# Overlapping the stages of a sandwich transformer kernel: filling inner attention beside its predecessors, and moving the feed forward's layer norm into inner attention

**Trace summary.** One profiled execution on the slowest core, in us unless ns is written; L12 is line 12 of the kernel. 1 busy time (PEld: TensorE's weight loads), 2 busy tenths in 40 slices (PEclk: granted clock), 3 DMA queues, 4 the chain that ended last, 5 costly groups with the idle time before them and its releaser, 6 DMA issues.

```text
span 2328.3 us, 37998 instructions; the slowest of 8 cores (2314.9 to 2328.3 us)
## 1 busy us (share of the span) xinstructions
PE 2032.1 (87%) x14544; PEld 984.2 (42%) x14544; DVE 1068.0 (46%) x1971; ACT 839.4 (36%) x1313; POOL 841.2 (36%) x945
## 2 busy tenths in 40 slices
PE   3799999996689997499999999689996499999998
PEld 1345555543244443244444443244543244444443
DVE  1355555552487786321332111487776311333334
ACT  1356556654355554311121100355554211122211
POOL 3556666563776662100100000776662100101101
PEclk8899999998799999599999999799998699999999
DMA  9400000014700000245304450700000255305723
GB/s 172 130 10 20 19 19 20 19 30 90 129 8 8 9 4 10 46 73 80 69 10 73 73 85 10 121 8 8 9 4 10 46 77 81 63 28 107 156 60 105
DMA packets 78876, 122.24 MB, mean 53 GB/s; under 512 B 5788, under 2 KB 55580, under 8 KB 78704
## 3 DMA queue, kind: packets, MB, share of 16 engines
q0 software_dynamic: 62320, 81.22, 21.6%
q1 hardware_dynamic: 16384, 38.60, 5.2%
HBM read 167.47 MB, written 16.78 MB: 79 GB/s over the span
## 4 chain that ended last, share of the span: by engine, by line
PE 64%; DVE 17%; POOL 8%; DMA 4%; issue 3%; ACT 3%; DVEq 0%; POOLq 0%; ACTq 0%; SPq 0%
PE pJ L685 7%; PE pJ L902 6%; PE pX L902 6%; PE pJ L827 4%; DVE cols L1171 4%; PE pJ L886 3%; PE pJ L887 3%; PE pS L886 3%; PE tbf L887 3%; PE tr L886 3%; PE pX L886 3%; PE pS L887 3%; PE pX L887 3%; POOL cols L438 2%; DMA h2B<-x_sb 2%
## 5 line engine op out<-in xcount | busy, mean ns | idle before, releaser
L420 POOL DMA_DIRECT2D w1bf<-w1p x44 | 39.6, 900 | 578.2 <-PE tbf L887 504.3
L1009 ACT ACTIVATE i_pt<-pX 128x768 bf16<-128x768 f32 (+2 forms) x232 | 159.1, 686 | 244.5 <-PE pX L782 232.9
L1171 DVE TENSOR_REDUCE cols<-pS 128x2 f32<-128x768 f32 (+2 forms) x232 | 185.0, 797 | 89.3 <-PE pS L756 85.8
L1301 DVE SCALAR_TENSOR_TENSOR geglu<-pX,b1a_sb,gelu 128x512 bf16<-128x512 f32 x88 | 62.0, 746 | 262.4 <-PE pX L887 262.4
L1118 DVE TENSOR_REDUCE cols<-pS 128x2 f32<-128x768 f32 (+2 forms) x128 | 115.1, 899 | 136.9 <-PE pS L618 122.7
L902 PE MATMUL pJ<-w2bf,geglu 128*128 128x512 bf16 x704 | 159.8, 380 | 1.8 <-DVE x_sb L1315 1.8
L902 PE MATMUL pX<-w2bf,geglu 128*128 128x512 bf16 x704 | 159.8, 380 | 0.0
L886 PE MATMUL pJ<-ln2T,w1bf 128*128 128x512 bf16 x352 | 138.2, 392 | 8.0 <-DVE ln2T L1271 4.3
L1071 ACT ACTIVATE gelu<-pS,b1g_sb 128x512 f32<-128x512 f32 (+1 forms) x88 | 55.7, 683 | 243.3 <-PE pS L887 243.3
L887 PE MATMUL pJ<-ln2T,w1bf 128*128 128x512 bf16 x352 | 138.0, 392 | 0.0
L1301 DVE SCALAR_TENSOR_TENSOR geglu<-tr,b1a_sb,gelu 128x512 bf16<-128x512 f32 (+1 forms) x44 | 33.0, 750 | 221.2 <-PE tbf L887 221.2
(11 more groups left out here) (196 smaller groups left out, 4295.9 us busy)
## 6 DMA issues: line engine op xcount, KB each, us to landing
w1bf<-w1p POOLq DMA_DIRECT2D x40, 1024.0 KB, 8.2
w2bf<-w POOLq DMA_DIRECT2D x2, 5376.0 KB, 39.3
x_scratch<-x_sb SPq DMA_DIRECT2D x16, 512.0 KB, 2.6
x1b<-x_scratch SPq DMA_DIRECT2D x16, 512.0 KB, 4.9
h2B<-x_sb POOLq DMA_DIRECT2D x32, 254.0 KB, 2.6
out<-x_sb SPq DMA_DIRECT2D x15, 512.0 KB, 3.0
i_wqkv<-wqkv POOLq DMA_DIRECT2D x2, 3072.0 KB, 23.9
x_sb<-x SPq DMA_DIRECT2D x1, 4096.0 KB, 17.9
```

Of the source, the lines that this page charges most:

```text
L1009: act.activation(bass.AP(IB[e // NT].pt[n % 3], 0, [[768, 128], [384, 2], [1, w]]), bass.AP(pX, 0, [[1024, 128], [512, 2], [1, w]]), AF.Ex ...
L1171: dve.tensor_reduce(i_mxp[e % 2][u % 2][:, u // 2 * 2:u // 2 * 2 + 2], bass.AP(pS, 0, [[1024, 128], [512, 2], [1, w]]), AX.X, ALU.max)._wa ...
L1301: dve.scalar_tensor_tensor(gg[0:ow, ht * 1024 + half * 512:ht * 1024 + half * 512 + 512], HB[ht % 2][2 + half][0:ow, :], b1a[l][0:ow, ht:h ...
```

**Starting point.**

| | us |
|---|---|
| median of 3 runs (lowest to highest) | 2327.98 (2326.76 to 2328.99) |
| profiled execution, its own time | 2330.09 |
| its span on the slowest core (all cores 2314.9 to 2328.3) | 2328.3 |
| TensorE (PE) busy | 2032.1 (87%) |
| VectorE (DVE) busy | 1068.0 (46%) |
| ScalarE (ACT) busy | 839.4 (36%) |
| GpSimd (POOL) busy | 841.2 (36%) |

**Computes.**

```python
x = x + _layernorm(_L0_attn_ref(_layernorm(x), ...))   # outer: 16 heads of 64, window 256, rms-normed q and k
x = x + _layernorm(_L0_ffn_ref(_layernorm(x), ...))    # inner model: two layers of the kind below
# _L0_ffn_ref, one layer:
def _layer(x, wqkv, qs, ksc, wo, lg, lb, w1, b1, w2, b2):
    h = shift_token(x)              # the second 512 channels come from the token before
    q, k, v = jnp.split(h @ wqkv, 3, axis=-1)      # 8 heads of 64
    q = l2norm(q) * qs
    k = l2norm(k) * ksc
    q, k = rotary_xpos(q, k)
    o = local_attention(q, k, v)    # window 512
    x = x + o @ wo
    h = shift_token(x)
    mu = h.mean(-1, keepdims=True)
    var = h.var(-1, keepdims=True)
    h = (h - mu) / jnp.sqrt(var + 1e-05) * lg + lb
    h = h @ w1 + b1                 # 1024 -> 2 * 2730
    a, g = jnp.split(h, 2, axis=-1)
    h = a * jax.nn.gelu(g, approximate=False)
    return x + h @ w2 + b2          # 2730 -> 1024
```

**Change tried.** Three pairs of stages overlap. The inner attention of layer 0 starts three iterations early: its iterations -3 to 0 are interleaved, phase by phase, with the outer attention's iterations 14 to 17. The inner attention of layer 1 has its iterations -3 to -1 interleaved, three phases at a time, with the `w2` sums of tiles 4 to 7 of layer 0's second half, which use one pair of banks in place of two there. The layer norm of a feed forward's first eight tiles moves into inner attention's own iterations: DVE takes the statistics, POOL the root (its existing `rsqrt`, three instructions), ACT scales both halves, TensorE transposes on the bank that inner attention's transposes take turns on (`HTURNS`), ACT evicts. The same functions, with both halves on ACT, serve the second half. The shifted copies `h2B` are issued by SyncE in place of POOL. `w1`'s first two groups load during inner attention; `w2` loads in row blocks during the first half instead of before inner attention. Buffers get other addresses, two sets for the feed forward, and `geglu` is laid out by tile, so its producer writes four runs of 128 columns. Turns on PSUM banks are counted over the merged order.

The core of the diff (addresses, and the same wrapping of loops on the other engines, are left out):

```diff
+    def w2_bank(l, tc, ii, n):
+        return pP[2 + n if (l, tc) == (0, 1) else 2 * (ii % 2) + n]
...
+    LN_IT = {i: i + 3 if i < 4 else i + 5 for i in range(8)}
+    HTURNS = {(7 + 6 * g + f // 2, 2 + 3 * (f % 2)): (g, f) for g in range(2) for f in range(4)}
+    AHEAD = NT + 1
+    def beside(ii, n):
+        g = 2 * (ii - 4) + n
+        return [(-3 + k // 8, k % 8) for k in range(3 * g, 3 * g + 3)] if g >= 0 else []
...
+    for it in ITS:
+        for p in range(8):
+            if p in TURNS and ok(it + TURNS[p][1]):
+                key = TURNS[p][0], it + TURNS[p][1]
+                take_turn(("outer",) + key, turned[key])
+            k, half, d = MAIN[p]
+            if ok(it + d):
+                take_pj(("outer", k, half, it + d), (oA_pj, pj_no[k, half, it + d] + 1))
+            if it >= AHEAD - 3:
+                order_inner(0, it - AHEAD, p)
+    for l in range(2):
+        for it in range(-3 if l else 1, NT + 2):
+            for p in range(8):
+                order_inner(l, it, p)
...
+        def shift(l, i):
+            dst = FB[l].h2B[i % 2]
+            sp.wait_ge(iV_x, 2 * (l * NT + i + 1))
+            if i >= 2:
+                sp.wait_ge(fA_ln, l * NT + i - 1)
+            sp.dma_start(dst[1:128, :], x_sb[0:127, i * D + 512:i * D + 1024]).then_inc(D_h2B[i % 2], 16)
+            if i:
+                sp.dma_start(dst[0:1, :],
+                             x_sb[127:128, (i - 1) * D + 512:(i - 1) * D + 1024]).then_inc(D_h2B[i % 2], 16)
...
+                first_rot(1)
+            for it in ITS:
+                if ok(it + 4) and it + 4 > (1 if l else 2):
+                    load_rot(l, it + 4)
+                for i in range(8):
+                    if LN_IT[i] == it + 1:
+                        shift(l, i)
+            for i in range(8, NT):
+                shift(l, i)
...
-        def shift(i, dst, signal):
-            pool.dma_start(dst[1:128, :], x_sb[0:127, i * D + 512:i * D + 1024]).then_inc(signal, 16)
-            if i:
-                pool.dma_start(dst[0:1, :],
-                               x_sb[127:128, (i - 1) * D + 512:(i - 1) * D + 1024]).then_inc(signal, 16)
-        def shift_ffn(l, i):
-            if i >= 2:
-                pool.wait_ge(fA_ln, l * NT + i - 1)
-            shift(i, h2B[i % 2], D_h2B[i % 2])
...
+        def ln_root(l, i):
+            e = l * NT + i
+            if e >= 2:
+                pool.wait_ge(fA_ln, e - 1)
+            rsqrt(f_mv[e % 2], f_rs[e % 2], f_nm[e % 2], fV_mv, e + 1, fG_rs)
...
+        def load_w2(l, a, z):
+            w2 = FB[l].w2
+            for k in range(a, z):
+                n = min(128, HID - k * 128)
+                pool.dma_start(w2[0:n, k * D:(k + 1) * D], dram[f"w2_{l}"][k * 128:k * 128 + n, :]).then_inc(D_w2, 16)
+            if z == NHT:
+                pool.dma_start(w2[HID_LAST:HID_LAST + 1, (NHT - 1) * D:NHT * D], dram[f"b2_{l}"]).then_inc(D_w2, 16)
...
+        def norm_turn(l, g, f):
+            pe.wait_ge(*turn_before["h", l, g, f])
+            if f == 0:
+                pe.wait_ge(fA_ln, l * NT + 4 * g + 4)
+            for jj in range(2):
+                for t in range(4):
+                    o = t * D + (2 * f + jj) * 128
+                    last = pe.transpose(tbf[:, (jj * 4 + t) * 128:(jj * 4 + t) * 128 + 128], FB[l].ln4[:, o:o + 128], id16[:])
+            last.then_inc(iP_T, 1)
...
                         turn_ln(2 * c + 3, 2 * (ii - 6) + 1)
+                    if woven:
+                        for it, p in beside(ii, n):
+                            inner_step(1, it, p)
...
+        for it in ITS:
+            for p in range(8):
+                outer_step(it, p)
+                if (it, p) == (AHEAD - 3, 0):
+                    pe.wait_ge(D_const2, 16 * NCONST2)
+                if it >= AHEAD - 3:
+                    inner_step(0, it - AHEAD, p)
         for l in range(2):
-            inner(l)
+            for it in range(1 - l, NT + 2):
+                for p in range(8):
...
             pe.wait_ge(iV_x, 2 * NT * (l + 1))
-            for k in range(2):
-                for f in range(4):
-                    turn_ln(4 * l + k, f)
             for tc in range(2):
...
-        def ln_group(l, G):
-            for k in range(5):
-                if k < 4:
-                    e = 4 * G + k
-                    act.wait_ge(fV_var, e + 1)
-                    act.activation(f_std[e % 2], f_mv[e % 2][:, 1:2], AF.Sqrt, bias=c_eps, scale=1.0).then_inc(fA_std, 1)
-                if k:
-                    e = 4 * G + k - 1
-                    act.wait_ge(fV_nr, e + 1)
-                    act.activation(ln4[:, (k - 1) * D + 512:k * D], h2B[e % 2][:], AF.Identity,
-                                   bias=f_nmr[e % 2], scale=f_rstd[e % 2]).then_inc(fA_ln, 1)
-        def ln_evict(l, G, f):
-            act.wait_ge(fP_T, 4 * G + f + 1)
+        def ln_tile(l, i):
+            e, B = l * NT + i, FB[l]
+            o = i % 4 * D
+            act.activation(B.ln4[:, o:o + 512], xt(i)[:, 0:512], AF.Identity, bias=f_nm[e % 2],
+                           scale=f_rs[e % 2])._wait_ge(fG_rs, e + 1)
+            act.activation(B.ln4[:, o + 512:o + D], B.h2B[e % 2][:], AF.Identity, bias=f_nm[e % 2],
+                           scale=f_rs[e % 2]).then_inc(fA_ln, 1)
+        def ln_out(l, G, f, bank, ready, n, done):
             for jj in range(2):
                 j = 2 * f + jj
-                last = act.activation(ln2T[:, j * 1024 + G % 2 * 512:j * 1024 + G % 2 * 512 + 512],
-                                      TB[1][:, jj * 512:jj * 512 + 512], AF.Identity,
-                                      bias=lnb[l][:, j:j + 1], scale=lng[l][:, j:j + 1])
...
+            if p in (0, 3, 4, 6) and ok(it + ITURNS[p][1]):
+                inner_turned(ITURNS[p][0], L + it + ITURNS[p][1])
+            if (it, p) in HTURNS:
...
+                inner_exponent(L + t, u)
+            if p == 7:
+                for i in range(8):
+                    if LN_IT[i] == it:
+                        ln_tile(l, i)
...
+        def ln_stats(l, i, n):
+            e, B = l * NT + i, FB[l]
+            p = e % 2
+            if n == 0:
+                if e >= 2:
+                    dve.wait_ge(fV_mv, e - 1)
+                if i == 0:
+                    dve.memset(B.h2B[0][0:1, :], 0.0).then_inc(fV_z, 1)
+                own.mark(dve.bn_stats(f_st[p][:, 0:6], xt(i)[:, 0:512])._wait_ge(iV_x, 2 * (e + 1)))
+                return
+            if i == 0:
+                dve.wait_ge(fV_z, l + 1)
+            own.mark(dve.bn_stats(f_st[p][:, 6:12], B.h2B[p][:])._wait_ge(D_h2B[p], 16 * shifts(l, i)))
+            if e >= 2:
+                dve.wait_ge(fG_rs, e - 1)
+            dve.bn_aggr(f_mv[p], f_st[p])._wait_ge(V_self, own.n).then_inc(fV_mv, 1)
...
-        def ln_group(l, G):
-            def stats(k):
-                e = 4 * G + k
-                p, i = e % 2, e % NT
-                if e >= 2:
-                    dve.wait_ge(fV_var, e - 1)
-                if i == 0:
-                    dve.memset(h2B[0][0:1, :], 0.0).then_inc(fV_z, 1)
-                    dve.wait_ge(fV_z, l + 1)
-                own.mark(dve.bn_stats(f_st[p][:, 0:6], xt(i)[:, 0:512]))
-                dve.wait_ge(D_h2B[p], 16 * shifts(l, i))
-                own.mark(dve.bn_stats(f_st[p][:, 6:12], h2B[p][:]))
-                own.wait()
-                if e >= 2:
-                    dve.wait_ge(fA_ln, e - 1)
-                dve.bn_aggr(f_mv[p], f_st[p]).then_inc(fV_var, 1)
-            stats(0)
...
-                                             HB[ht % 2][2 + half][0:ow, :], b1a[l][0:ow, ht:ht + 1],
-                                             gl[half][0:ow, :], ALU.add, ALU.mult).then_inc(fV_gg, 1)
+                    out = B.gg[0:ow, half * 4 * NHT * 128:(half + 1) * 4 * NHT * 128].rearrange(
+                        "p (t k) -> p t k", t=4)[:, :, ht * 128:ht * 128 + 128]
+                    dve.scalar_tensor_tensor(out, HB[ht % 2][2 + half][0:ow, :].rearrange("p (t k) -> p t k", t=4),
+                                             b1a[l][0:ow, ht:ht + 1],
+                                             B.gl[half][0:ow, :].rearrange("p (t k) -> p t k", t=4),
+                                             ALU.add, ALU.mult).then_inc(fV_gg, 1)
...
                     dve.wait_ge(fP_2, 16 * c + 2 * ii + n + 1)
                     dve.tensor_add(xt(i)[:, n * 512:n * 512 + 512], xt(i)[:, n * 512:n * 512 + 512],
-                                   pP[2 * (ii % 2) + n][:]).then_inc(fV_x, 1)
+                                   w2_bank(l, tc, ii, n)).then_inc(fV_x, 1)
+                    if (l, tc) == (0, 1):
+                        for it, p in beside(ii, n):
+                            inner_step(1, it, p)
                     if l and tc:
...
+        for it in ITS:
+            for p in range(8):
+                outer_step(it, p)
+                if it >= AHEAD - 3:
+                    inner_step(0, it - AHEAD, p)
...
```

(282 more changed lines are left out.)

414 lines of the change are left out of this document (156 added, 258 removed).

**After the run.** The kernel now needs 3.9% less time.

The changed kernel takes 2238.9 us (median), against 2328.2 us for the kernel before on the same chip: a ratio of 0.9614, 95% interval 0.9595 to 0.9633, so 89 us less. The sum of the prediction had 139 us, its forecast 133.

What follows compares the result with a forecast made beforehand. Where the change acts, no engine was taken to bound the kernel, but chains of single instructions across engines. Gains of 37 + 78 + 24 = 139 us give 2189 us; 6 us more make 2195 us, range 2160 to 2240 us.

Steps and rivals of the forecast that it cites:

- Drain and fill share one stretch: Outer attention's drain (56 us) and first inner attention's fill (58 us), 114 us together, would share 77 us: 37 us gained.
- The layer norm's stretches vanish: Layer norm ahead of each feed forward, 55 us: would nearly vanish, about 50 us gained in each of two layers.
- lengthen inner attention by 11 us: Statistics and transposes of 8 tiles, moved into inner attention, would lengthen it by 11 us: 39 us left per layer.
- Three iterations of the second fill go beside the sums: Second inner attention's fill, 58 us: three of four iterations, about 40 us, go beside sums; matmuls, 16 us, stay: 24 gained.
- The second half's statistics, taken as free: In the feed forwards, statistics and roots of the second half were taken to cost nothing.
- the 6 us allowed for streams that block each other in order: Added to the sum's 2189 us for in-order streams that block each other: 6 us, giving 2195 us.

**Why the prediction came 44 us short.**

The kernel became 89 us faster, and the main cause is the layer norm's place. Before, a chain of single instructions across VectorE, ScalarE, TensorE and copies stood between inner attention's last output projection and the first `w1` matmul, 52.5 and 53.2 us in the two layers; now this stretch is 4.7 and 4.8 us. With this part alone (without the two overlaps of fills, with the slow copies mended, and with the loads and layouts that go with it) the kernel took 2225 us, 103 us less than before, and these two stretches are 96 of the 105 us between the traces.

The forecast was 2195 us, in a range of 2160 to 2240 us; the measured 2239 us lies 1 us inside its upper end. That is luck: the three gains of the sum came out near or above their forecast, 148 us in the slowest cores' traces for 139, and a cost that it had not priced took 62 us of them back. Point by point:

- *Drain and fill share one stretch, 37 us.* The mechanism was right: the traces differ by 35 us there (31 us in the medians of the eight cores), and with this overlap undone the kernel took 30 us more. The stretch was taken at the sum of TensorE's busy time plus a little; it came out a little longer, since the filling tile still waits for single steps: at 577 to 619 us TensorE is busy 30 of 42 us at a granted clock of 0.83, and the other 12 us are five kinds of wait of 5 us or less each.
- *The layer norm's stretches vanish, 50 us each, and lengthen inner attention by 11 us.* The first half was right, 48 us each. The second was too high: inner attention grew by 3 and 2 us of about 280 (medians of eight cores; 4 us on the slowest), and by 1 to 3 us with fast copies. VectorE and TensorE had gaps between the steps of a tile's chain, and tiles in the middle stayed 20.0 us apart with the layer norm as without it. The added instructions were priced by their duration although next to no one waited for them.
- *Three iterations of the second fill go beside the sums, 24 us.* About right: 25 us between the traces and 25 us (give or take 7) in the run with the weaving undone, where the trace gives 20 us to the weaving itself.
- *The second half's statistics, taken as free.* This is the step that failed, and with it the 6 us allowed for streams that block each other in order. The first halves, beside which these statistics run, became 32.1 and 29.5 us longer (28 and 27 us in the medians of the eight cores), more than the whole shortfall of 44 us: without the 62 us the gain would have been 151 us. The statistics need a copy of each tile shifted by one row, 127 rows and one row. The change moved these copies from GpSimd's queue to SyncE's, and 127 rows there run on about one of 16 DMA engines (share 0.07, 26 GB/s, 10 us for 254 KB); from GpSimd's queue they landed in 2.6 us before the change. VectorE takes these statistics ahead of its residual sums, which alone free the banks of the `w2` sums. So VectorE waited 49.2 us for copies in the first layer, where it had waited 14.3; TensorE, which had not waited, waited 14.4 us for banks and 13.9 us for normalised tiles there (12.4 and 13.8 us in the second layer) and restarted at half clock. With the rows cut into 112 and 15, nothing else changed, the kernel took 2179 us; with the copies back on GpSimd's queue, 2179 us too. A rival, that the chain is long because the roots of the layer norm stand behind weight loads in GpSimd's order, would have left the time as it was when the rows were cut.

The Trainium skill, "DMA: Bandwidth & Descriptors", section "Why a DMA increments its semaphore by 16 and not by 1", says that a DMA's count of engines is the largest number up to 16 that divides the slowest dimension of both sides, one for 127 partitions, and that some direct copies from GpSimd's queue are an exception, whose 127 partitions go to all 16. The traces agree with that rule: a share of 0.07 of 16 engines for 127 rows on SyncE's queue, 2.6 us for 112 rows there, and 2.8 us for 127 on GpSimd's.

The diff showed the queue change in plain sight. In inner attention the same slow copies did no harm: VectorE waited 0.0 us for them there, with 20 us from tile to tile, and with fast copies inner attention was 0 to 1 us shorter. Only where VectorE needs several in a row did they set the time.

**What to carry to other kernels.**

A change that moves work off a seam, a stretch between two stages, should be priced by the chain that is left, not by the durations of what moves: work put into the gaps of another chain cost 1 to 3 us of 280 here, where its durations came to 11. What a diff moves along the way (a queue, an issuing engine, an order on one engine) is a term of the sum too; look for who waits for it, above all where an in-order engine has it ahead of the work that frees a buffer. When a copy slows after such a move, read the mean DMA share first: here a share of 0.07, near one sixteenth, with no other traffic was one engine's work, and cutting the 127 rows into 112 and 15 mended it.

**What was not expected of the hardware.**

A copy of 127 rows of 2 KB from SyncE's queue moved 26 GB/s at a DMA share of 0.07, and held its own queue up: behind it one issue took 0.87 us on SyncE, the next two 6.30 and 9.92 us, against 0.60 us for its own. The same bytes in 112 and 15 rows landed in 2.6 and 2.4 us.
